# A two-layer decoder on eight cores: setup products and cosine rotation moved from VectorE to ScalarE and GpSimd, and all calls reordered

**Trace summary.** One profiled execution on the slowest core, in us unless ns is written; L12 is line 12 of the kernel. 1 busy time (PEld: TensorE's weight loads), 2 busy tenths in 40 slices (PEclk: granted clock), 3 DMA queues, 4 the chain that ended last, 5 costly groups with the idle time before them and its releaser, 6 DMA issues.

```text
span 129.1 us, 3495 instructions; the slowest of 8 cores (127.8 to 129.1 us)
## 1 busy us (share of the span) xinstructions
PE 113.2 (88%) x1415; PEld 75.7 (59%) x1415; DVE 79.4 (62%) x234; ACT 60.8 (47%) x142; POOL 20.8 (16%) x59
## 2 busy tenths in 40 slices
PE   5997899799798999977999788898779989989972
PEld 1364586668564536544996554785435655657962
DVE  0649999396849750454069997757777710464660
ACT  3246409259351257437947389003431197346140
POOL 7100005900500000012000118100000000137200
PEclk9999999999999999999999999999999999999995
DMA  3889998000000000000000000000000000000000
GB/s 66 185 218 290 99 285 320 20 0 0 5 3 0 5 0 0 5 0 0 0 0 0 0 8 0 8 5 0 5 0 0 5 0 0 5 0 0 0 0 20
DMA packets 2613, 5.03 MB, mean 39 GB/s; under 512 B 659, under 2 KB 1702, under 8 KB 2470
## 3 DMA queue, kind: packets, MB, share of 16 engines
q1 hardware_dynamic: 2598, 4.81, 15.0%
HBM read 4.75 MB, written 0.07 MB: 37 GB/s over the span
## 4 chain that ended last, share of the span: by engine, by line
PE 72%; DVE 16%; issue 5%; ACT 5%; POOL 0%; DVEq 0%; ACTq 0%; POOLq 0%
PE banks L1347 7%; PE banks L1615 5%; PE banks L1551 5%; PE banks L1329 5%; PE banks L1605 4%; PE banks L1373 4%; PE banks L1341 3%; PE banks L1770 3%; PE banks L1714 3%; PE banks L1633 3%; DVE q_win L890 3%; PE banks L1572 3%; PE banks L1370 2%; DVE shift L969 2%; PE banks L1686 2%
## 5 line engine op out<-in xcount | busy, mean ns | idle before, releaser
L969 DVE TENSOR_REDUCE shift<-banks 128x8 f32<-128x616 f32 x16 | 12.1, 793 | 1.6 <-PE banks L1551 1.6
L497 ACT ACTIVATE lnv<-mv,eps 128x2 f32<-128x2 f32 x14 | 4.1, 294 | 15.4 <-DVE mv L809 15.2
L1329 PE MATMUL banks<-zeros 128*128 128x512 bf16 x23 | 8.9, 489 | 1.4 <-POOL zeros L343 1.4
L1551 PE MATMUL banks<-k_heads,qx 32*128 32x308 f32 x64 | 9.0, 442 | 0.5 <-DVE shift L969 0.5
L981 DVE TENSOR_TENSOR oT<-banks,den_rT 128x256 f32<-128x256 f32 x4 | 1.7, 425 | 12.2 <-PE banks L1605 6.2
L535 ACT ACTIVATE win_exp<-banks 128x512 f32<-128x512 f32 x8 | 4.5, 599 | 8.7 <-PE banks L1448 8.7
L804 DVE BATCH_NORM_STATS2 stats<-banks 128x6 f32<-128x128 f32 x16 | 4.1, 297 | 5.8 <-PE banks L1373 4.5
L1341 PE MATMUL banks<-ident_sb,xn 128*128 128x128 f32 x24 | 6.4, 306 | 1.2 <-DVE xn L813 1.1
L564 ACT ACTIVATE probs<-banks,mask_col 128x512 f32<-128x512 f32 x8 | 5.0, 688 | 5.2 <-PE banks L1572 5.2
L512 ACT ACTIVATE xnT_row<-banks 128x256 f32<-128x256 f32 x10 | 3.8, 383 | 7.2 <-PE banks L1341 7.1
L1615 PE MATMUL banks<-probs,pack_b 128*32 128x256 f32 (+1 forms) x96 | 7.2, 384 | 0.0
(11 more groups left out here) (228 smaller groups left out, 282.6 us busy)
## 6 DMA issues: line engine op xcount, KB each, us to landing
pack_e<-in_pack_e SPq DMA_DIRECT2D x1, 1038.5 KB, 14.2
pack_b<-in_pack_b SPq DMA_DIRECT2D x1, 835.5 KB, 10.1
pack_a<-in_pack_a SPq DMA_DIRECT2D x1, 709.5 KB, 6.9
pack_c<-in_pack_c SPq DMA_DIRECT2D x1, 514.0 KB, 13.7
pack_d<-in_pack_d SPq DMA_DIRECT2D x1, 353.0 KB, 11.6
pack_m<-in_pack_m SPq DMA_DIRECT2D x1, 320.0 KB, 7.0
X<-in_x SPq DMA_DIRECT2D x2, 128.0 KB, 3.3
rows<-in_rows SPq DMA_DIRECT2D x1, 256.0 KB, 12.6
```

The source lines that it names most:

```text
L969: dve.tensor_reduce(shift[b][:, c, 2 * i:2 * i + 2, 0:GH], banks[b][:, 2 * i:2 * i + 2, 0:GK].rearrange("p g (h k) -> p g h k", k=S2), AX. ...
L1329: pe.matmul(target[:, :], zeros[:, 0:P], zeros[:, :], start=True, stop=True)
L1551: mm = pe.matmul(bank[b][g][:, 0:GK], qx[b][group, tok(c)], k_heads[l][group, :, :].rearrange("p h s -> p (h s)"), start=(l == 0), stop=Tr ...
```

**Starting point.**

- median of 3 runs: 132.45 us (131.13 to 132.49)
- the profiled execution: its own time: 130.84 us
- its span, slowest of 8 cores (127.8 to 129.1 us): 129.1 us
- TensorE matmul busy (PE): 113.2 us, 88%
- TensorE weight load busy (PEld): 75.7 us, 59%
- VectorE busy (DVE): 79.4 us, 62%
- ScalarE busy (ACT): 60.8 us, 47%
- GpSimd busy (POOL): 20.8 us, 16%
- chain that ended last, by engine: PE 72%, DVE 16%, issue 5%, ACT 5%

**Reference program.**

```python
def reference(x, ctx_1024, mask, ...):        # x: (2, 512, 128), ctx_1024: (2, 77, 128), fp32
    x = x + L0_attn(layernorm(x))             # 16 heads of 8, 4 key heads, window 32, RMS norm, rotary
    x = x + L0_xattn(layernorm(x), ctx_1024)  # 16 heads of 8, 77 keys, softmax
    x = x + L0_ffn(layernorm(x))              # 128 -> 512 -> 128, gelu
    x = x + L1_attn(layernorm(x))             # linear attention, see below
    x = x + L1_xattn(layernorm(x), ctx_1024, ctx_1024, mask)
    x = x + L1_ffn(layernorm(x))              # mixture chosen by an autoencoder's loss, see below

def L1_attn(x):
    q, k, v = split(silu(x @ Wq)), split(silu(x @ Wk)), split(x @ Wv)
    q, k = rope(q), rope(k)                   # t * cos + rot * sin
    energy = (q @ k.T) * tril(ones)           # no softmax
    out = merge(energy @ v) * sigmoid(x @ Wg1 @ Wg2)
    return (layernorm(out) * ln_w + ln_b) @ Wo

def L1_ffn(x):                                # for each of 8 rows of 128 tokens
    base = x @ W_base + b_base
    h = relu(x @ W_enc[n] + b_enc[n])         # 8 experts
    recon = h @ W_dec[n] + b_dec[n]
    top1 = argmin(mean((recon - x) ** 2), over n)
    adp = connected_idx[top1]
    return base + relu(x @ W_down[adp] + b_down[adp]) @ W_up[adp] + b_up[adp]
```

**Patch.** Five things change in what is computed where. ScalarE copies the second cross attention's keys (adding their bias), mask columns and values and the expert products from PSUM to SBUF, in four calls before the second batch's SiLU. GpSimd forms from these copies the per-head keys and values and the products of the Gram weights. GpSimd multiplies both batches' SiLU outputs by the cosine table, which VectorE did. The small Gram bias terms stay on VectorE but later in its list. And the calls of all engines stand in another order, in every stage; of this the diff below shows the linear attention and the end.

```diff
+            def spread_setup_keys():
+
+                pool.wait_ge(pack_in["b"], 16)
+                pool.wait_ge(setup_copied, 1)
+                pool.tensor_tensor(k_heads[1][:, :, :], setup_keys_sb[:, :].unsqueeze(1).broadcast_to([P, GH, S2]),
+                                   w("b", "scaled_head").unsqueeze(2).broadcast_to([P, GH, S2]), ALU.mult
+                                   ).then_inc(vx_done[1], 1)
+
+            def spread_setup_values():
+                pool.wait_ge(pack_in["b"], 16)
+                pool.wait_ge(setup_copied, 3)
+                values = setup_values_sb[:, :].rearrange("p (r g e) -> p r g e", r=NR, g=NG)
+                same = w("b", "same_head").rearrange("p (r e) -> p r e", r=4)
+                for r in range(2):
+                    pool.tensor_tensor(vx[1][:, r, :, :], values[:, r, :, :],
+                                       same[:, r, :].unsqueeze(1).broadcast_to([P, NG, WIN]), ALU.mult).then_inc(vx_done[1], 1)
+                pool.tensor_tensor(vx[1][:, 2, :, :].rearrange("p (k g) e -> p k g e", g=2),
+                                   values[:, 2, :, :].rearrange("p (k g) e -> p k g e", g=2),
+                                   same[:, 2:4, :].unsqueeze(1).broadcast_to([P, 2, 2, WIN]), ALU.mult).then_inc(vx_done[1], 1)
+
+            def gram_weights(a):
+
+                pool.wait_ge(pack_in["e"], 16)
+                pool.wait_ge(setup_copied, EXPERTS_COPIED)
+                pool.tensor_tensor(gram_w[:, a, H_AT[a]:H_AT[a] + P], experts_sb[:, tok(a)], w("e", "same_expert"), ALU.mult
+                                   ).then_inc(split_step, 1)
+                pool.tensor_scalar(gram_w[:, a, X_AT[a]:X_AT[a] + P], w("e", "w_dec")[:, tok(a)], -2.0, None, ALU.mult
+                                   ).then_inc(split_step, 1)
+
+            def rotate_by_cos(b):
+
+                pool.wait_ge(lin_act[b], SILU_ACT)
+                pool.tensor_tensor(by_cos[b][:, :, :], act_qk[b][:, 0, :, :],
+                                   w("a", "cos")[:, T * b:T * (b + 1)].unsqueeze(1).broadcast_to([P, 2, T]), ALU.mult
+                                   ).then_inc(v_room[b], 1)
...
             bias_room()
-            short_ones()
             split_bias()
             linear_value_room(1)
             linear_value_room(0)
             add_row(0, LN_F0)
             add_row(1, LN_F0)
+            rotate_by_cos(0)
+            gram_weights(0)
+            rotate_by_cos(1)
             spread_values(0)
+            gram_weights(1)
             sum_states(0)
+            spread_setup_keys()
             spread_values(1)
             sum_states(1)
+            spread_setup_values()
             own_of_x(0)
             own_of_xT(0)
+            own_of_xT(1)
             own_of_x(1)
-            own_of_xT(1)
 
 
...
+            def copy_setup_keys():
+
+                act.wait_ge(pack_in["b"], 16)
+                act.wait_ge(kx_ps[1], 2)
+                act.activation(setup_keys_sb[:, :], KV_BANKS[1][0][:, 0:S2], ACT.Identity, bias=w("b", "bk1")
+                               ).then_inc(setup_copied, 1)
+
+            def copy_mask_columns():
+                act.wait_ge(kx_ps[1], 2)
+                act.activation(mask_col[:, :], KV_BANKS[1][0][:, MASK_AT:MASK_AT + NR], ACT.Copy).then_inc(setup_copied, 1)
+
+            def copy_setup_values():
+                act.wait_ge(kx_ps[1], 2)
+                act.activation(setup_values_sb[:, :], KV_BANKS[1][1][:, 0:NR * P], ACT.Copy).then_inc(setup_copied, 1)
+
+            def copy_experts():
+
+                act.wait_ge(expert_ps, 1)
+                act.activation(experts_sb[:, :], bank[1][3][:, 0:2 * P + 2 * NE], ACT.Copy).then_inc(setup_copied, 1)
...
             ln_root(1, LN_ATT1)
             silu_tables()
             silu(0)
             copy_xnT(1, LN_ATT1)
+            copy_setup_keys()
+            copy_mask_columns()
+            copy_setup_values()
+            copy_experts()
             silu(1)
+            split_queries(0, 0)
             copy_keys(0)
-            tanh_gate(0)
-            split_queries(0, 0)
             split_queries(0, 1)
             split_queries(0, 2)
             split_queries(0, 3)
             copy_keys(1)
+            tanh_gate(0)
             split_queries(1, 0)
+            tanh_gate(1)
             split_queries(1, 1)
             split_queries(1, 2)
             split_queries(1, 3)
-            tanh_gate(1)
             log_exp_tables()
             ln_log(0, LN_GATE)
...
                 keys = KV_BANKS[l][0][:, 0:S2].unsqueeze(1).broadcast_to([P, GH, S2])
                 heads = w("b", "scaled_head").unsqueeze(2).broadcast_to([P, GH, S2])
-                if l:
-                    dve.scalar_tensor_tensor(k_heads[l][:, :, :], keys, w("b", "bk1"), heads, ALU.add, ALU.mult
-                                             ).then_inc(vx_done[l], 1)
-                else:
-                    dve.tensor_tensor(k_heads[l][:, :, :], keys, heads, ALU.mult).then_inc(vx_done[l], 1)
+                dve.tensor_tensor(k_heads[l][:, :, :], keys, heads, ALU.mult).then_inc(vx_done[l], 1)
 
...
-            def rotate_part(b, i):
-                t, name = ((by_cos, "cos"), (by_sin, "sin"))[i]
-                dve.wait_ge(lin_act[b], SILU_ACT)
-                if i:
-                    dve.wait_ge(swapped[b], 2)
-                dve.tensor_tensor(t[b][:, :, :], act_qk[b][:, i, :, :], table(name, b), ALU.mult).then_inc(rope_parts[b], 1)
+            def rotate_by_sin(b):
+                dve.wait_ge(swapped[b], 2)
+                dve.tensor_tensor(by_sin[b][:, :, :], act_qk[b][:, 1, :, :], table("sin", b), ALU.mult).then_inc(rope_parts[b], 1)
 
             def rotated_queries(b):
-                dve.wait_ge(rope_parts[b], 3 + 2)
+                dve.wait_ge(rope_parts[b], 3 + 1)
+                dve.wait_ge(v_room[b], 4)
                 dve.tensor_tensor(qT[b][:, :], by_cos[b][:, 0, :], by_sin[b][:, 0, :], ALU.subtract).then_inc(q_done[b], 1)
 
             def rotated_keys(b):
-                dve.wait_ge(rope_parts[b], 3 + 2)
+                dve.wait_ge(rope_parts[b], 3 + 1)
+                dve.wait_ge(v_room[b], 4)
                 dve.tensor_tensor(kT[b][:, NOW], by_cos[b][:, 1, :], by_sin[b][:, 1, :], ALU.subtract).then_inc(k_done[b], 1)
...
-            def gram_weights(a):
+            def gram_biases(a):
 
                 dve.wait_ge(pack_in["e"], 16)
-                dve.wait_ge(expert_ps, 1)
-                dve.tensor_tensor(gram_w[:, a, H_AT[a]:H_AT[a] + P], bank[1][3][:, tok(a)], w("e", "same_expert"), ALU.mult
-                                  ).then_inc(gram_w_done, 1)
-                dve.tensor_scalar(gram_w[:, a, X_AT[a]:X_AT[a] + P], w("e", "w_dec")[:, tok(a)], -2.0, None, ALU.mult
-                                  ).then_inc(gram_w_done, 1)
-                dve.scalar_tensor_tensor(b_sum[:, a, :], bank[1][3][:, 2 * P + NE * a + 4 * a:2 * P + NE * a + 4 * a + 4], 2.0,
+                dve.wait_ge(setup_copied, EXPERTS_COPIED)
+                dve.scalar_tensor_tensor(b_sum[:, a, :], experts_sb[:, 2 * P + NE * a + 4 * a:2 * P + NE * a + 4 * a + 4], 2.0,
                                          w("e", "of_expert"), ALU.mult, ALU.mult).then_inc(gram_w_done, 1)
-                dve.wait_ge(gram_w_done, 4 * a + 3)
+                dve.wait_ge(gram_w_done, 2 * a + 1)
                 dve.tensor_reduce(gram_w[:, a, ONE_AT[a]:ONE_AT[a] + 1], b_sum[:, a, :], AX.X, ALU.add).then_inc(gram_w_done, 1)
 
...
@@ -1068,6 +1123,7 @@
 
             def weigh_gram():
                 dve.wait_ge(gram_w_done, GRAM_W)
+                dve.wait_ge(split_step, GRAM_PART)
                 dve.wait_ge(gram_done[0], 2)
...
             norm_stats(1, LN_ATT1, 0)
             norm_stats(1, LN_ATT1, 1)
-            normalise(0, LN_ATT1, 1)
             norm_moments(1, LN_ATT1)
-            gram_weights(0)
-            gram_weights(1)
             normalise(1, LN_ATT1, 0)
-            cross_setup_values(1)
             normalise(1, LN_ATT1, 1)
-            cross_setup_keys(1)
-            mask_columns()
             swap_linear(0)
-            rotate_part(0, 0)
-            rotate_part(0, 1)
+            rotate_by_sin(0)
             copy_values(0)
             rotated_keys(0)
+            rotated_queries(0)
             swap_linear(1)
-            rotated_queries(0)
-            rotate_part(1, 0)
-            rotate_part(1, 1)
+            rotate_by_sin(1)
+            rotated_keys(1)
+            copy_values(1)
             chunk_states(0, 0)
-            rotated_keys(1)
             chunk_states(0, 1)
-            bias_squares()
             rotated_queries(1)
-            copy_values(1)
-            causal(0, 1, 0)
             chunk_states(1, 0)
             chunk_states(1, 1)
+            causal(0, 1, 0)
             causal(0, 1, 1)
             causal(0, 0, 0)
+            causal(1, 1, 0)
             causal(0, 0, 1)
-            causal(1, 1, 0)
             causal(1, 1, 1)
```

(134 more changed lines are left out.)

76 lines of the change are left out of this document (31 added, 45 removed).

**Estimate beforehand.** It took most of the chain that sets the end to be matmuls, with TensorE waiting on VectorE's results in the linear attention. 132.45 - 0.9 - 0.4 + 0.2 gave about 131.3 us, 8 times in 10 between 129.6 and 132.9.

**Outcome.** New time over old: 1.0077, so slower.

The changed kernel took 132.95 us (median of 20 runs) against 131.61 us for the kernel before (20 runs). The ratio is 1.0077, with a 95% interval of 1.0044 to 1.011: about 1.0 us slower, where 1.1 us faster had been forecast. Eight executions of the changed kernel, slowed by a lower granted clock on some cores, count in its median but not in the ratio, so the medians lie 1.3 us apart.

The account below looks back on a forecast made before the run.

Parts of the forecast that it names:

- The other orders I take as nothing either way: All stages outside the linear attention and the end: the new order of calls neither gains nor loses, 0 us.
- a gain of 0.9 us was forecast: Second layer's linear attention: earlier second-batch keys, and states and a filler matmul out of the way, save 0.9 us.
- on the side of the gain: Linear attention: states and a filler matmul out of the way of later work, counted within the 0.9 us.
- the copies fit into ScalarE's idle time: Linear attention: four new copies, 967 columns, estimated at 1.5 us, just about fill ScalarE's 1.39 us gap before the second SiLU.
- little of the removed work lies on the chain: Linear attention: some 4 us leave VectorE's queue, but little of it is on the chain that sets the end.
- The second batch's keys were to come 0.8 us earlier: Linear attention: with the second cosine at about 75 us on GpSimd, these keys come about 0.8 us before 76.20 us.
- the 1.4 us estimated from its 256-column addition: Linear attention: GpSimd does 256 columns in 0.72 us, so a 512-column cosine takes about 1.4 us, against VectorE's 0.68.
- 0.4 us was forecast: The end: adapter's first matmuls and two middles move behind loss and choice; scaled middles needed before last matmuls; 0.4 us won.
- The 0.2 us that the forecast took as lost to the Gram biases: Second layer: Gram biases now precede the score maxima, which loses 0.2 us.
- a way to the other side: Linear attention: GpSimd well over 1.4 us, copies delay the second SiLU, both batches' keys 1 us or more late; about 134 us.

**Why the prediction was wrong.**

The forecast was 1.1 us less; the kernel got about 1.0 us slower (132.95 us against 131.61 us, ratio 1.0077). It started from 132.45 us, the median of three executions; over 20 the kernel before takes 131.61 us, so the same gain would have led to 130.5 us and not to 131.3. The main cause is the order of the calls in the first layer. With every call up to the end of the first feed-forward put back into the old order, and the moved work left where the change puts it, the ratio to the kernel before fell from 1.0077 to 0.9968, which is 1.4 us.

**The step that failed: the forecast set all changes of order outside the linear attention and the end at nothing ("The other orders I take as nothing either way").** In the first layer they cost 1.5 us in the traces. An order of calls can't be set to nothing before its waits are read. Two places in the first layer carry it.

*The first layer norm.* The change puts the second batch's statistics ahead of the first batch's normalisation in VectorE's list. The second batch's x lands later, and VectorE can't pass a waiting call. VectorE's timeline of the kernel before, core 6:

```profile
3.94 0.25 DVE L809 BATCH_NORM_AGGREGATE mv<-stats 128x2 f32<-128x6 f32 x2
4.85 0.60 DVE L813 TENSOR_SCALAR xn<-X,mv,rstd 128x128 f32<-128x128 f32 x2 [0.66 <-ACT rstd L502]
```

and of the kernel after, core 6:

```profile
3.53 0.25 DVE L878 BATCH_NORM_AGGREGATE mv<-stats 128x2 f32<-128x6 f32 x2
5.70 0.29 DVE L873 BATCH_NORM_STATS2 stats<-X 128x6 f32<-128x128 f32 x1 [1.92 <-DMA X<-in_x]
5.91 0.33 DVE L882 TENSOR_SCALAR xn<-X,mv,rstd 128x128 f32<-128x128 f32 x1
```

The moments come earlier here (3.53 against 3.94 us), and the first batch is still normalised 1.06 us later (5.91 against 4.85), because 1.92 us go by waiting for the other batch's DMA. TensorE and ScalarE have the same fault in their lists: a transpose and a logarithm of the second batch stand ahead of the first batch's projection and copy. With the old order of this norm alone put back in the changed kernel, the ratio to before was 0.9999 (0.9953 to 1.0045), that is 0.8% gone. With VectorE's part alone put into the kernel before, it was 1.0217 (1.0125 to 1.0309): the trace shows 0.87 us of this, the first exponent of the first cross attention at 45.65 us instead of 44.78, and the rest goes with a granted clock of 0.964 to 0.968 on the slowest core in three of the four executions.

*The start of the first cross attention.* The first batch's score matmuls and their first maximum go ahead of the second batch's residual, output matmuls and statistics. The second batch's logarithm then starts at 39.60 us instead of 37.88 (core 4, this order alone in the kernel before), and its statistics and normalisation fall between the first batch's maxima on VectorE. The first exponent comes 0.68 us later after the first query copy (8.59 against 7.91 us), and with this order alone the kernel takes 1.0043 times the time of before (1.0012 to 1.0074).

Together, 0.87 and 0.68 us, the two are the 1.54 us by which the last GELU ends later. Nothing behind them takes the delay up: from the first exponent of the first cross attention to the last GELU it is 19.38 us before and 19.37 us after.

**The linear attention: a gain of 0.9 us was forecast, none came.** It was to come from VectorE's shorter queue, by which the second batch's keys would be earlier, and from TensorE doing the states ahead of the linear products. From the last GELU to the gate norm's first logarithm each core needs 22.15 to 22.84 us before (median 22.49). After, six cores need 22.46 to 22.76 us and two need 23.94. With the moved work and the new order of this stage alone in the kernel before, the ratio was 1.0047 (1.0003 to 1.0091).

The two cores are those whose granted clock fell in this stage. Two stretches of core 0, in the kernel before (columns: PE, PEld, DVE, ACT and POOL busy, granted clock):

```profile
72.00:78.00 6.00, 4.81 (x57) 2.90 (x55) 5.44 (x15) 4.05 (x11) 1.90 (x6) 1.00 0.00 1
78.00:82.00 4.00, 3.48 (x107) 2.40 (x109) 3.86 (x8) 2.44 (x5) 2.53 (x8) 1.00 0.02 6
```

and in the kernel after:

```profile
72.00:78.00 6.00, 4.07 (x30) 2.94 (x29) 5.30 (x11) 4.35 (x12) 5.36 (x8) 1.00 0.01 3
78.00:82.00 4.00, 3.99 (x42) 2.46 (x42) 1.86 (x6) 3.32 (x8) 3.84 (x13) 0.57 0.01 2
```

In its second stretch core 0 went from 2.4 GHz (1.00) to the lower of the clock's two levels, 1.2 GHz, for most of the time. In the 6 us behind the start of the first SiLU, TensorE is busy 4.68 or 4.69 us on all 24 cores of the three kernels that were traced with the old linear attention, and on none of them the clock falls in this stage. It is busy 4.11 to 4.17 us on all 40 cores of the five kernels with the new one, and on 12 of them the clock falls, 5.8 to 7.4 us behind that start. Why on these 12 and not on the other 28, the traces don't show, and no run gave TensorE its work back. One of two filler matmuls was taken out of this stage, which the forecast counted on the side of the gain. The time of the kernel is that of its slowest core, so a fall on one core is enough to cost.

Right was that the copies fit into ScalarE's idle time before the second SiLU (736 columns, not the 967 of the forecast, in 1.06 us), and that little of the removed work lies on the chain. Most of that work stood where VectorE now waits for the first SiLU, 1.31 us (core 6, timeline after):

```profile
72.36 0.01 DVE L1046 LOAD_MASK_SELECT probs<-probs  x1 [1.31 <-ACT probs L654]
```

The second batch's keys were to come 0.8 us earlier; measured from the first SiLU they came 0.18 us earlier (5.44 against 5.62 us). The forecast's own numbers didn't allow 0.8: a cosine product that starts on GpSimd at about 75 us and takes 1.4 us ends behind the 75.4 us at which the keys, which need it, were to start.

The other term that failed is the price of running both engines at once. GpSimd's cosine took 1.29 us, near the 1.4 us estimated from its 256-column addition, but the sine product beside it took 1.11 and 1.08 us instead of 0.68. On core 6 it ends at 74.24 us, 0.55 us after the cosine does (73.69). It looks as if most of its own work had waited for that. The shuffle at 72.36, with one SBUF input, took 0.74 us beside the same cosine and 0.73 us before: no loss. GpSimd's Gram product likewise took 0.88 us there, where it takes 0.45 us with no such product beside it. The Trainium skill, "SBUF — State Buffer", section "Who interferes with whom", says that a VectorE instruction with two SBUF inputs contends with a GpSimd instruction that reads SBUF, that their shared ports are an exclusive lock, and that the order of issue decides which of them is held up. The traces agree in kind: the sine product, second to start, lost 0.43 us of the 0.56 us for which the cosine ran on, and the Gram product behind it 0.43 us of 0.55 us. The Trainium skill, "GPSIMD Engine Reference", section "Engine selection", puts two-input elementwise work there at about twice VectorE's time; 1.29 against 0.68 us is 1.9 times.

Even so, the move of the cosine isn't what takes the gain away. With both products back on VectorE, in the changed kernel's order, the stretch from the second SiLU to the last query split grew from 7.02 to 7.27 us: 1.2 us of cosine came back, and the second sine product still lost 0.27 us to the Gram product on GpSimd. On the cores with an undisturbed clock the whole stage grew with it, to 22.71 to 23.10 us. Up to the last query split the changed kernel needs 7.02 us and the kernel before 6.29; behind it, to the gate norm's logarithm, 6.92 us on most cores against 7.17 to 7.85, and that cancels it. VectorE's queue from the first shuffle to the end of the second batch's queries is 6.13 us long before (71.22 to 77.35) and 6.64 us after (72.36 to 79.00). From start to start, 1.2 us of cosine are gone, but the two sine products take 0.96 us more, the value copy now stands ahead of the queries (0.33 us), and each shuffle holds its successor, which needs it, for 0.77 us instead of 0.62. No run takes the order and the stretching apart.

**The end: 0.4 us was forecast, 0.06 us came.** Two middles and the adapter's first matmuls were moved behind the choice of the expert. The choice is made 0.49 us earlier (2.14 against 2.63 us after the last Gram matmul). The last matmuls need the scaled middles as well, and these now stand behind the choice: the matmuls start 0.89 us after it instead of 0.47, and so 3.03 us after the last Gram matmul instead of 3.10. The forecast had named this and still kept 0.4 us. The ends of the two stages, 4.58 and 4.52 us, differ by 0.06.

**The 0.2 us that the forecast took as lost to the Gram biases, now ahead of the second layer's maxima, aren't borne out.** From the gate norm's logarithm to the sums' logarithm a core needs 22.08 us before and 22.31 us after (medians). But with the first layer's order put back, and the biases left at their new place, it is 22.08 us again, and with the biases at their old place and VectorE's first layer norm in the new order it is 22.34 us.

**A gain that I hadn't seen**: from the second cross attention's sums to the last Gram matmul the kernel after takes 0.78 us less (12.25 against 13.03 us). It comes from the order there: with all the moved work but the old order of the end it is 13.02 us. The likely reason is that TensorE finishes the first batch's values before the second batch's sums, which no run isolates. In all runs with the new order of the end, the stretch from the sums' logarithm to the scaled middles is 14.9 us, in all with the old one 15.75 us.

The prediction also named a way to the other side: GpSimd well over its 1.4 us, and both batches' keys late by 1 us or more. GpSimd took 1.29 us, and the keys weren't late after their SiLU; only the stretched sine product is seen of it. The time was lost at about 5 us and between 37 and 46 us, ahead of the linear attention, at which both looked.

**What to carry to other kernels.**

Where a change permutes calls, walk each engine's list for a call that waits for something later than its successor needs: a DMA that lands last, or the other batch. Here two such places cost 0.87 and 0.68 us, and the end came later by both. Before work goes to GpSimd to run beside VectorE, count how many of VectorE's neighbours read two SBUF operands, as here each such pair that overlapped lost some 0.4 us. And where the time is that of the slowest core, look at every core's granted clock before a stage is called slower: a stage can keep its length on six cores and lose 1.4 us on two.

**What the runs showed of the hardware.**

TensorE's clock fell on single cores for a stretch: in the linear attention, as shown above, and at the end. The chain on which the forecast of the end was built came from core 2 of the kernel before, and there the last matmuls, behind a stretch of short VectorE work, ran slow. Two stretches of the kernel before, core 2 and then core 6 (columns: PE, PEld, DVE, ACT and POOL busy, granted clock):

```profile
124.00:129.00 5.00, 2.25 (x10) 1.83 (x10) 1.25 (x6) 0.69 (x2) 0.00 (x0) 0.63 0.04 13
```

```profile
124.00:129.00 5.00, 1.57 (x10) 1.26 (x10) 0.95 (x4) 0.69 (x2) 0.00 (x0) 0.71 0.04 13
```

The same eight matmuls took 1.83 us on core 2 and 1.16 us on core 6. The granted clock is the mean over the stretch of two levels, 2.4 GHz (1.00) and 1.2 GHz; 0.63 against 0.71 says that core 2 was at the lower one for longer. Comparing core 2 of before with a core of after, the end would seem 0.7 us shorter, though its median is 0.06 us shorter. A stage should be compared on several cores.
